# Moving one GpSimd product from beside the last attention's softmax to behind it

## The chip, the cores and the metric

The kernel runs on one core of a Trainium2 chip. The metric is the device time of one launch in microseconds (us). Five engines run their own instruction streams and meet through semaphores: TensorE (PE, with its weight loads shown as PEld), VectorE (DVE), ScalarE (ACT), GpSimd (POOL) and SyncE (SP), which here only issues DMAs.

## The reference, cut to what matters

The network takes 128 nodes of 768 features through four pairs of a graph layer and a feed-forward layer, each added to the running `x`. The part around the change is the end of the first graph layer and the start of the first feed-forward layer:

```
e     = leaky_relu(alpha_s[src] + alpha_d[dst], 0.2)       # second attention layer, one head
alpha = softmax of e over the edges that end in a node
x     = x + (sum over edges of alpha * h[src]) + b2
n     = layernorm(x)
comb  = top-2 softmax of n @ gate_w + gate_b               # 8 experts
feats = two features of a tridiagonal Green function of n @ v_w + v_b
y_e   = gelu(n @ w1[e] + b1[e]) @ w2[e] + b2[e]
x     = x + sum_e comb[e] * y_e + bk_scale * (clip(feats) @ out_w + out_b)
```

The kernel handles `b2`, `out_w` and `out_b` as eleven rows of 768: eight expert biases, two rows of `out_w`, one `out_b`. The last three are multiplied by `bk_scale`, the first eight by one, in a single product of 11 x 768 elements. A matmul with the eleven columns of `comb` (eight shares, two features, a one) then adds them all to the feed-forward result.

## The kernel before, in words

Everything is in 32-bit floats with the nodes on the 128 partitions. Weights stream through a ring of eight SBUF slots, loaded by SP; small rows are loaded by POOL's and ACT's own DMA queues. Nothing is scheduled automatically: each engine's program is written out by hand in one function, and an engine runs it strictly in that order, stopping at each `wait_ge(semaphore, value)`.

The first graph layer has eight attention heads, numbered 0 to 7. The second graph attention layer is treated as head 8, "the last attention". Its steps, in order of time:

- DVE computes the source and target scores of each node and signals `alpha_ready` 9 (L939).
- PE turns the source scores into a row (L1536), then fills its time with edge sums, `sum_edges(range(14, 29))` (L1569), which belong to a later layer.
- DVE's `head_softmax` (L824 to L834) adds the scores, applies the leaky ReLU, takes the row maximum; ACT takes the exponential (L550); DVE multiplies by the edge counts with a row sum (L831, reads the two SBUF tiles `att` and `count`), takes the reciprocal (L833) and divides (L834). That last step signals `attn_ready` 9.
- PE transposes the attention (L1542), ACT copies it out of PSUM (L518), PE multiplies it with the features (L1639), DVE adds the residual and collects the layernorm statistics (L952, L746, L766, L767).
- POOL takes the inverse root of the variance (L402), DVE uses it at the gate (L774).

POOL prepares the feed-forward layer meanwhile. When `alpha_ready` reaches 9 and its two loads (`bk_scale` into `g1`, the eleven rows into `g2`) have landed, it clears `g3` (L461), waits for that, multiplies `g2` by `g1` into `g3` (L462) and signals `tail_ready`. Then it fills constants: the start `state` of the Green function (L463 to L470), a column of `comb` (L471), padding of `lin` (L472), and `combT` (L473). DVE waits for the constants (`bk_const`) at the gate; PE waits for `tail_ready` before the matmul with the eleven rows (L1702); POOL itself waits for it before it reloads `g1` (L477). `g3` and `g4` were DVE scratch in the score steps, which is why the clearing waits for `alpha_ready` 9.

Of the kernel before, what the change touches and what calls it, by code (L numbers as in the profile page):

```python
# [18 lines left out]
ALU = mybir.AluOpType  # L19
# [81 lines left out]
def build(nc, a, out):  # L101

    ctx = ExitStack()
    with ctx:
        def sb(name, shape, dt=F32):
            return ctx.enter_context(nc.sbuf_tensor(name, shape, dt))

        def sem(name):
            return ctx.enter_context(nc.semaphore(name))
# [7 lines left out]
        g1 = sb("g1", [P, D])  # L117
        g2 = sb("g2", [P, D])
        g3 = sb("g3", [P, D])
# [82 lines left out]
        S = {}  # L202

        def s(name):

            if name not in S:
                S[name] = sem(name)
            return S[name]
# [36 lines left out]
        def cell(name, n=1):  # L245

            if name not in cell_at:
                cell_at[name] = sum(w for _, w in cell_at.values()), n
            lo, w = cell_at[name]
            assert w == n and lo + n <= 128  # L250
            return cells[:, lo:lo + n]
# [143 lines left out]
        def _(pool):  # L395
            def link(ins):
                chained(pool, "pool_step", ins)

            def inverse_root(k, root=rstd[:], of=var[:], half=mhalf):

                pool.wait_ge(s("var_ready"), k)
                pool.tensor_tensor(root, of, half, ALU.pow).then_inc(s("rstd_ready"), 1)  # L402
# [33 lines left out]
            def load_row(dst, name, n=D):  # L436
                pool.dma_start(dst, broadcast_row(a[name], n)).then_inc(s("in_" + name), 16)
# [21 lines left out]
            pool.wait_ge(s("spec_in"), 32)  # L459
            pool.wait_ge(S["alpha_ready"], 9)  # L460
            link(pool.memset(g3[:], 0.0))  # L461
            pool.tensor_tensor(g3[0:11, :], g2[0:11, :], g1[0:11, :], ALU.mult).then_inc(s("tail_ready"), 1)  # L462
            link(pool.memset(state, 0.0))  # L463
            for d in range(2):

# [5 lines left out]
            pool.memset(comb[:, 10:11], 1.0).then_inc(s("bk_const"), 1)  # L471
            pool.memset(lin[:, E0 + 1:E0 + 7], -BIG).then_inc(s("bk_const"), 1)  # L472
            pool.memset(combT[:], 0.0).then_inc(s("bk_const"), 1)  # L473
            inverse_root(2)
            load_row(avec[:], "l1_b1", 2 * D)
            pool.wait_ge(s("tail_ready"), 1)
# [1695 lines left out]
```

## Time and profile before

| | |
|---|---|
| median of 3 runs | 352.17 us (351.64 to 352.48) |
| the profiled execution | 351.26 us |
| its span, first to last instruction | 349.4 us |
| granted TensorE clock in the span | 1.00 |
| PE, DVE, ACT, POOL busy | 97%, 51%, 19%, 11% of the span |
| last attention, from POOL's clearing to the end of the softmax | 150.6 to 154.1 us |

Times in the rows are microseconds from the start of the span unless a column says ns. A matmul's end is modelled by the profiler, so a busy PE is not necessarily one at its peak. "Idle before, releaser" in brackets is how long the engine stood still ahead of a row and which instruction ended that.

### The profile page before, as it was taken

Reading aid. Unit: us, or ns where it says so; the run is one execution under the profiler, and the core shown is the slowest. Engines: PE = TensorE matmul, PEld = TensorE weight load, DVE = VectorE, ACT = ScalarE, POOL = GpSimd, SP = SyncE. Lnnn points to the kernel's source line nnn. Section 1 sums busy time; section 2 is a strip of 40 time slices with the busy share of each in tenths; the row PEclk is TensorE's granted clock in tenths of the full one; section 3 lists DMA queues with packets and bytes.
Section 4 is the critical chain, followed back from the end, with each engine's and each line's share of the span. In section 5 each row is a group of like instructions: output and inputs, shape, how many; then the busy total and the mean of one; then the engine's idle time right before and its main releaser. Section 6 shows DMA issues by size and latency. Waiting matters only on the chain.

```text
span 349.4 us, 4172 instructions
## 1 busy us (share of the span) xinstructions
PE 339.2 (97%) x1581; PEld 215.3 (62%) x1585; DVE 178.2 (51%) x534; ACT 67.8 (19%) x157; POOL 38.8 (11%) x64
## 2 busy tenths in 40 slices
PE   7999999999999999989999999999999999999997
PEld 3565656565656666546555655576646698966754
DVE  4946345666747485566773753542852501172431
ACT  2002011010101111102110331014314412073120
POOL 4900000020000000232022000021230100000000
PEclk9999999999999999999999999999999999999999
DMA  8999999999882858998999667576725800000001
GB/s 285 428 374 429 430 411 419 425 423 364 319 317 91 325 218 336 427 387 307 395 428 385 258 252 267 176 276 237 270 64 234 305 12 0 2 0 3 0 0 45
DMA packets 10501, 90.18 MB, mean 258 GB/s; under 512 B 2169, under 2 KB 2822, under 8 KB 6386
## 3 DMA queue, kind: packets, MB, share of 16 engines
q1 hardware_dynamic: 8238, 84.91, 61.5%
q0 software_dynamic: 848, 3.61, 3.0%
q10 hardware_dynamic: 1396, 1.40, 1.2%
q8 instruction: 12, 0.20, 0.2%
q14 instruction: 7, 0.06, 0.1%
HBM read 89.53 MB, written 0.39 MB: 257 GB/s over the span
## 4 chain that ended last, share of the span: by engine, by line
PE 87%; DVE 6%; DMA 3%; issue 1%; SPq 1%; ACT 0%; POOL 0%; DVEq 0%
PE ps L1562 16%; PE ps L1528 15%; PE ps L1507 7%; PE ps L1951 7%; PE ps L1754 5%; PE ps L1735 4%; DMA ring<-in_gat_w 3%; PE ps L1550 3%; PE ps L1628 2%; PE ps L2063 2%; PE ps L2022 2%; PE ps L2083 2%; PE ps L1868 2%; PE ps L1984 1%; PE ps L1650 1%; PE ps L1439 1%
## 5 line engine op out<-in xcount | busy, mean ns | idle before, releaser
L1528 PE MATMUL ps<-ring,xT 128*128 128x512 f32 (+1 forms) x168 | 56.7, 486 | 0.5 <-DMA ring<-in_gat_w 0.5
L1562 PE MATMUL ps<-ring,h 128*128 128x512 f32 (+1 forms) x168 | 55.6, 486 | 0.0
L1562 PEld LDWEIGHTS ps<-ring,h 128*128 128x128 f32 x168 | 31.2, 190 | 21.9 <-issue 20.1
L1528 PEld LDWEIGHTS ps<-ring,xT 128*128 128x128 f32 x168 | 30.9, 191 | 19.6 <-issue 16.6
L812 DVE CUSTOM_DVE_ANT_0 g<-h,avec 128x768 f32<-128x768 f32 x8 | 7.7, 958 | 35.3 <-ACT h L518 21.8
L518 ACT ACTIVATE h<-ps 128x768 f32<-128x768 f32 (+6 forms) x24 | 13.8, 576 | 60.2 <-PE ps L1528 16.2
L1507 PE MATMUL ps<-ring,xT 128*128 128x512 f32 (+1 forms) x72 | 24.1, 488 | 0.1
L904 DVE TENSOR_SCALAR ring<-ring,idxb,ewb 128x128 bf16<-128x128 bf16 x99 | 22.5, 305 | 0.0
L1507 PEld LDWEIGHTS ps<-ring,xT 128*128 128x128 f32 x72 | 13.4, 190 | 9.3 <-issue 8.4
L402 POOL TENSOR_TENSOR rstd<-var,mhalf 128x1 f32<-128x1 f32 x8 | 4.7, 583 | 118.1 <-DVE var L1392 53.4
L1754 PE MATMUL ps<-ring,h 128*128 128x512 f32 (+1 forms) x48 | 16.4, 492 | 0.0
L1951 PE MATMUL ps<-g,ring 128*128 128x128 f32 x144 | 16.4, 275 | 0.0
L1951 PEld LDWEIGHTS ps<-g,ring 128*128 128x128 f32 x144 | 16.2, 192 | 0.0
L1735 PE MATMUL ps<-ring,xT 128*128 128x384 f32 x48 | 16.1, 488 | 0.0
L518 ACT ACTIVATE xT<-ps 128x256 f32<-128x256 f32 x18 | 6.9, 383 | 33.0 <-PE ps L1455 22.7
L559 ACT ACTIVATE g<-g 128x768 f32<-128x768 f32 x8 | 6.7, 842 | 33.4 <-DVE g L846 33.4
L1439 PE MATMUL ps<-shiftm 128*128 128x512 bf16 x35 | 10.2, 425 | 2.7 <-POOL shiftm L408 2.1
L550 ACT ACTIVATE att<-att,soft 128x128 f32<-128x128 f32 x9 | 3.6, 401 | 47.6 <-DVE soft L829 47.6
L1754 PEld LDWEIGHTS ps<-ring,h 128*128 128x128 f32 x48 | 8.8, 190 | 6.1 <-issue 5.6
L1735 PEld LDWEIGHTS ps<-ring,xT 128*128 128x128 f32 x48 | 8.9, 190 | 5.6
L1550 PEld LDWEIGHTS ps<-attnT,h 128*128 128x128 f32 x96 | 12.0, 192 | 0.4
L853 DVE SCALAR_TENSOR_TENSOR h<-g 128x768 f32<-128x768 f32 x8 | 8.9, 1115 | 6.4 <-ACT g L559 6.4
(413 smaller groups left out, 484.7 us busy)
## 6 DMA issues: line engine op xcount, KB each, us to landing
ring<-in_gat_w SPq DMA_DIRECT2D x15, 2304.0 KB, 11.9
avec<-in_gat_a SPq DMA_DIRECT2D x9, 768.0 KB, 10.0
ring<-in_l_w SPq DMA_DIRECT2D x3, 2304.0 KB, 18.5
ring<-in_gat_w SPq DMA_DIRECT2D x6, 384.0 KB, 5.7
ring<-in_l_w SPq DMA_DIRECT2D x2, 1152.0 KB, 12.5
ring<-in_l1f_w1a SPq DMA_DIRECT2D x1, 2304.0 KB, 12.5
ring<-in_l1f_w1b SPq DMA_DIRECT2D x1, 2304.0 KB, 10.8
ring<-in_l1f_w2a SPq DMA_DIRECT2D x1, 2304.0 KB, 14.6
```

Of the source, the lines that this page charges most:

```text
L518: return nc.scalar.activation(dst, src, ACT.Copy)
L812: link(nc.vector.tensor_tensor_reduce(g3[:], hp, avec[:, 0:D], 1.0, 0.0, ALU.mult, ALU.add, alpha[:, par, 0:1]))
L853: nc.vector.scalar_tensor_tensor(out=h2[:, par * D:(par + 1) * D], in0=g2[:], scalar=-1.0, in1=g1[:], op0=ALU.add, op1=ALU.max).then_inc(S ...
L904: last_ = nc.vector.tensor_scalar(oh_src[:, 1 + k, e, :], iotab, idxb[:, 1, e:e + 1], ewb[:, k, e:e + 1], ALU.is_equal, ALU.mult)
L1439: mm(bank(spare), some[:, 0:P], some[:, 0:WIN], start=True, stop=True)
L1507: last = mm(ps[:, at + lo:at + hi], xT[:, c, :], w[:, c, lo:hi], start=(c == 0), stop=(c == C - 1))
L1528: last = mm(ps[:, at + lo:at + hi], xT[:, c, :], w[:, c, lo:hi], start=(c == 0), stop=(c == C - 1))
L1550: last = mm(ps[:, 6 * WIN + c * P:6 * WIN + (c + 1) * P], h1[:, par * D + c * P:par * D + (c + 1) * P], attnT[:, par, :], start=True, stop ...
L1562: last = mm(ps[:, 4 * WIN + lo:4 * WIN + hi], h2[:, par * D + c * P:par * D + (c + 1) * P], w[:, c, lo:hi], start=(n == 0 and c == 0), sto ...
L1735: last_ = mm(bank(g, H0), xT[:, c, :], weights[:, c, lo:lo + H0], start=(c == 0), stop=(c == C - 1))
L1754: last_ = mm(ps[:, lo:hi], h2[:, g * H0 + c * P:g * H0 + (c + 1) * P], weights[:, 3 * (g % 2) + c, lo:hi], start=False, stop=(g == 3 and c ...
L1951: last_ = mm(to, weights[:, c, o * P:(o + 1) * P], operand(c), start=(c == 0), stop=(c == chunks - 1))
```

## The change

The product leaves its place behind the clearing of `g3` and stands behind the last constant, with a new wait for `attn_ready` 9, the signal of the last attention's final softmax step. Everything else is the same, in the same order.

```
--- before.py
+++ after.py
@@ -459,7 +459,6 @@
             pool.wait_ge(s("spec_in"), 32)
             pool.wait_ge(S["alpha_ready"], 9)
             link(pool.memset(g3[:], 0.0))
-            pool.tensor_tensor(g3[0:11, :], g2[0:11, :], g1[0:11, :], ALU.mult).then_inc(s("tail_ready"), 1)
             link(pool.memset(state, 0.0))
             for d in range(2):
 
@@ -471,6 +470,8 @@
             pool.memset(comb[:, 10:11], 1.0).then_inc(s("bk_const"), 1)
             pool.memset(lin[:, E0 + 1:E0 + 7], -BIG).then_inc(s("bk_const"), 1)
             pool.memset(combT[:], 0.0).then_inc(s("bk_const"), 1)
+            pool.wait_ge(S["attn_ready"], 9)
+            pool.tensor_tensor(g3[0:11, :], g2[0:11, :], g1[0:11, :], ALU.mult).then_inc(s("tail_ready"), 1)
             inverse_root(2)
             load_row(avec[:], "l1_b1", 2 * D)
             pool.wait_ge(s("tail_ready"), 1)
```

POOL's instructions from the clearing of `g3` to the first load behind it, in the kernel before (`h2` holds `state`; in brackets the semaphores that the instruction waits for):

```order
L461 MEMSET g3 128x768 [waits alpha_ready,spec_in]
L462 TENSOR_TENSOR g3<-g2,g1 11x768 [waits pool_step]
L463 MEMSET h2 128x32
L467 MEMSET h2 128x2 [waits pool_step]
L471 MEMSET comb 128x1
L472 MEMSET lin 128x6
L473 MEMSET combT 128x128
L402 TENSOR_TENSOR rstd<-var,mhalf2 128x1 [waits var_ready]
L437 DMA avec<-in_l1_b1 128x1536
```

Seven more small fills of `h2` (L468 to L470 and L467 to L470 again) stand behind the L467 row and are left out here. The product comes second, with all the fills behind it. The same stretch of POOL's program in the changed kernel, where lines up to the product are one lower and later ones one higher:

```order
L461 MEMSET g3 128x768 [waits alpha_ready,spec_in]
L462 MEMSET h2 128x32 [waits pool_step]
L466 MEMSET h2 128x2 [waits pool_step]
L470 MEMSET comb 128x1
L471 MEMSET lin 128x6
L472 MEMSET combT 128x128
L474 TENSOR_TENSOR g3<-g2,g1 11x768 [waits attn_ready]
L402 TENSOR_TENSOR rstd<-var,mhalf2 128x1 [waits var_ready]
L437 DMA avec<-in_l1_b1 128x1536
```

The product moved behind twelve fills, waits for the end of the softmax instead of for the clearing, and now stands directly ahead of the inverse root. No other engine's order changes.

## Rows read from the trace of the kernel before

**Rows 1.** The page: busy time (share of the span) and instructions of each engine.
```profile
PE 339.2 (97%) x1581; PEld 215.3 (62%) x1585; DVE 178.2 (51%) x534; ACT 67.8 (19%) x157; POOL 38.8 (11%) x64
```
**Rows 2.** Chain of waits, the last attention: start us, us, what.
```profile
150.57 0.34 PE ps L1536
...
151.00 0.36 DVE att L824
...
151.71 0.30 DVE soft L829
...
152.03 0.41 ACT att L550
...
152.46 1.03 DVE att L831
...
153.73 0.37 DVE att L834
...
154.14 0.34 PE ps L1542
```
**Rows 3.** Instructions of single lines: count, ns min/median/max, first to last start, shape.
```profile
L824 DVE SCALAR_TENSOR_TENSOR att<-ps,alpha,absent x9: 332/340/352, 21.5 to 151.0; 128x128 f32<-128x128 f32 x9
L831 DVE CUSTOM_DVE_ANT_0 att<-att,count x9: 291/291/1028, 23.0 to 152.5; 128x128 f32<-128x128 f32 x9
L834 DVE TENSOR_SCALAR att<-att,soft x9: 286/286/356, 23.5 to 153.7; 128x128 f32<-128x128 f32 x9
L853 DVE SCALAR_TENSOR_TENSOR h<-g x8: 952/958/2223, 33.2 to 140.2; 128x768 f32<-128x768 f32 x8
```
**Rows 4.** POOL in order of time: start us, us, what, [idle before <-releaser].
```profile
75.55 1.80 POOL L449 TENSOR_TENSOR xb<-x,row 128x768 f32<-128x768 f32 x1 [28.32 <-DMA bias<-in_fc_b]
...
150.63 0.75 POOL L461 MEMSET g<- 128x768 f32 x1 [7.19 <-DVE alpha L939]
151.47 1.87 POOL L462 TENSOR_TENSOR g<-g 11x768 f32<-11x768 f32 x1
153.29 0.11 POOL L463 MEMSET h<- 128x32 f32 x1
...
153.81 0.20 POOL L473 MEMSET combT<- 128x128 f32 x1
158.79 0.68 POOL L402 TENSOR_TENSOR rstd<-var,mhalf 128x1 f32<-128x1 f32 x1 [4.78 <-DVE var L767]
...
160.07 0.54 POOL L477 DMA_DIRECT2D g<-in_l_b  x1
```
**Rows 5.** DVE in order of time, one row of head 2 and the stretch after the softmax.
```profile
75.94 2.22 DVE L853 SCALAR_TENSOR_TENSOR h<-g 128x768 f32<-128x768 f32 x1 [0.91 <-ACT g L559]
...
156.07 0.69 DVE L952 TENSOR_TENSOR x<-ps,xb 128x512 f32<-128x512 f32 x1 [1.99 <-PE ps L1639]
...
158.55 0.15 DVE L767 TENSOR_SCALAR var<-mv 128x1 f32<-128x1 f32 x1
158.62 0.74 DVE L769 TENSOR_SCALAR xn<-x,mv 128x384 f32<-128x384 f32 x2
159.78 0.42 DVE L789 COPY xT<-ps 128x256 f32<-128x256 f32 x1 [0.42 <-PE ps L1455]
161.61 0.23 DVE L774 SCALAR_TENSOR_TENSOR lin<-ps,rstd,rows 128x9 f32<-128x9 f32 x1 [1.40 <-PE ps L1654]
```
**Rows 6.** PE in order of time.
```profile
150.73 2.60 PE L1569 MATMUL ps<-ring 128*128 128x384 bf16 x15
154.14 0.33 PE L1542 MATMUL ps<-shiftm,att 128*128 128x128 f32 x1 [0.81 <-DVE att L834]
...
176.63 1.56 PE L1702 MATMUL ps<-g,combT 128*128 128x512 f32 x4
```
**Rows 7.** Whom PE waited for from 150 us on: us in total, times, longest; first and last of nine.
```profile
PE ps L1542 <- DVE att L834: 0.8, 1, 0.8
...
PE ps L1826 <- DVE g L1222: 0.2, 1, 0.2
```
**Rows 8.** SP's DMA issues in order of time, and one load's KB and us from issue to landing.
```profile
160.35 0.49 SPq L352 DMA_DIRECT2D ring<-in_l_wu  x1
160.89 1.07 SPq L352 DMA_DIRECT2D ring<-in_l1f_w2a  x1
...
ring<-in_l1f_w2a SPq DMA_DIRECT2D x1, 2304.0 KB, 14.6
```

More of the change, by code:

```diff
@@ L461, in _ @@
             link(pool.memset(g3[:], 0.0))
-            pool.tensor_tensor(g3[0:11, :], g2[0:11, :], g1[0:11, :], ALU.mult).then_inc(s("tail_ready"), 1)
             link(pool.memset(state, 0.0))
@@ L473, in _ @@
             pool.memset(combT[:], 0.0).then_inc(s("bk_const"), 1)
+            pool.wait_ge(S["attn_ready"], 9)
+            pool.tensor_tensor(g3[0:11, :], g2[0:11, :], g1[0:11, :], ALU.mult).then_inc(s("tail_ready"), 1)
             inverse_root(2)
```

## The prediction

> **What bounds the kernel now.** I read the page's busy shares first: PE is busy for 97% of the span [rows 1], so only time that PE stands still, or work that it need not do, can come off. Then I read whom PE waited for behind the place of the change: the view lists nine waits from 150 us on, and the longest of all is PE's transposition of the last attention standing 0.81 us for the final step of the softmax [rows 6, 7]. No DMA is among the nine. Third, the chain of waits around it: from PE's score row at 150.57 to the transposition at 154.14 it runs through DVE and ACT, one softmax step after another, and one step stands out: L831 with 1.03 us, longer than any of its neighbours of 0.30 to 0.41 us [rows 2]. Fourth, that line by itself: of nine executions, one per head, minimum and median are 291 ns and the maximum is 1028 ns, so the step is normally 0.29 us and only this last one is long [rows 3].
>
> Fifth, who else runs then: POOL's product L462 runs from 151.47 to about 153.34, and POOL's next instruction starts at 153.29 [rows 4]. L831 starts at 152.46, in the middle of it, and ends at 153.49, 0.2 us after POOL has gone on. Taking 0.29 us off that end gives 153.20: the step looks as if it did its work only once the product was through. The trace has a second such pair. In head 2, POOL's 1.80 us sum L449 starts at 75.55; DVE's L853, median 0.958 us, starts at 75.94 and takes 2.22 us, the maximum of its eight [rows 3 to 5]. Its end, 78.16, less 0.96 is 77.20, again within 0.15 us of the end of POOL's instruction (77.35). Both DVE steps read two SBUF tiles. So a two-input POOL instruction under way makes such a DVE step stand until it ends. The Trainium skill says the same of the port that both engines use ("SBUF — State Buffer", section "SBUF: two separate sides"): it is a lock, held for a whole instruction by whichever starts first. The two pairs agree with it.
>
> **The change part by part.** *Removed from beside the softmax: the product.* L831 returns to 0.291 us, which saves 1.028 - 0.291 = 0.737 us. L834, median 286 ns, took 356 ns in this head, while POOL filled `combT` from 153.81 to 154.01 [rows 3, 4]; that fill moves to before L831, so another 0.070 us goes. Sum on the chain: 0.807 us.
>
> *What is late next.* PE fills the wait with fifteen edge-sum matmuls, which end at 150.73 + 2.60 = 153.33 [rows 6]. The softmax now ends at 154.10 - 0.81 = 153.29, and 0.04 us pass from there to PE's start [rows 2], so the transposition starts at 153.33. Softmax and edge sums end together, and PE's standing of 0.81 us is used up almost to the last hundredth. A larger gain is not to be had here; I take 0.80.
>
> *Moved earlier: the fills.* They took from 153.29 to 154.01, 0.72 us [rows 4]; they now start where the product did and run from 151.47 to 152.19, beside the end of L827, L829 and ACT's exponential. For a fill beside a softmax step the rows give two bounds. L824 ran beside the last 0.4 us of the 0.75 us clearing L461 and stayed within its usual 332 to 352 ns, a price of 0; L834 beside the `combT` fill paid 0.07 [rows 3, 4]. From below, nothing can be gained. From above, if a fill held DVE as the product did, L829 (start 151.71) would stand until 152.19, 0.48 us. The row nearest to it is L824, so I take 0. By the rule named above the value would be 0 for L827 too: it says that two SBUF inputs conflict only with a POOL instruction that reads SBUF, and a fill reads none.
>
> *Moved later: the product.* Its new wait ends with the softmax at 153.29. POOL's answer to a DVE signal is read from L402: the variance ends at 158.70, POOL starts at 158.79, 0.09 us [rows 4, 5]. So the product starts at 153.38 and, at the 1.80 us of L449 or the 1.87 of L462, ends between 155.18 and 155.25. DVE has nothing to do in that time: after the softmax it stands 1.99 us for the attention's matmul and takes up the residual L952 at 156.07, which becomes 155.27 [rows 5]. The product just fits into the gap. If it overran it by a little, L952 would have to be held for it to matter; it reads one PSUM and one SBUF operand, and no row shows such a step beside a POOL product. Bounds: 0, and 0.2 us for an overrun that I can't exclude; I take 0, since the gap holds it by the rows.
>
> *What is queued behind the waiting product on POOL.* The inverse root L402, whose input comes at 158.70 - 0.80 = 157.90, 2.7 us after the product ends; then two loads, the second of which needs `tail_ready` and was issued at 160.07 [rows 4]. `tail_ready` is otherwise waited for by PE at 176.63 [rows 6], about 20 us later. None becomes late. DVE's wait for the constants at the gate, 161.61, is met 1.8 us earlier than before.
>
> *Does the gain last to the end?* From L1542 on PE, ACT and DVE hand on to each other, and the edge sums and the warming matmuls stand behind L1639 in PE's order, so all shift together. What doesn't shift is data under way. The unit of the ring that PE needs next, just ahead of the matmul at 176.63 [rows 6], has its last part issued at 160.35, ahead of a load issued at 160.89 that has wholly landed 14.6 us later, at 175.5 [rows 8]; that later load is 2304 KB, so its own transfer takes most of those microseconds, and the unit before it lands well ahead. No wait of PE behind 150 us is for a DMA [rows 7]. I count no loss.
>
> Sum: 351.26 - 0.80 = 350.46 us for the profiled execution (its span 349.40 becomes 348.60, with 1.86 around it). The median of the three runs, 352.17, is 0.91 above that execution; the same saving gives **351.37 us**, 0.23% less.
>
> **The rivals.**
>
> *The fills hold the softmax instead.* L829 stands until 152.19 and the chain loses 0.48 of the 0.80: 352.17 - 0.32 = 351.85. For it speaks only L834's 0.07; against it L824 beside the clearing.
>
> *The gain is hidden or doesn't come.* Either the product isn't what stretches L831, or a load that doesn't move takes the gain back further on: 352.17. Against the first speaks the second pair in head 2; against the second the nine waits without a DMA. One execution can't show how much the loads of the first heads vary, so some chance stays.
>
> *Slower: the product misses its gap.* The lock would work the other way round: if the product started after 155.27, DVE could be first, and POOL would stand while DVE goes through residual, statistics, centring and the copy of the transposed rows without a long pause, until 160.20 - 0.80 = 159.40 [rows 5]. The product would end at 161.27, the inverse root at 161.95 instead of the 158.67 it should have, and the gate step L774, due at 160.81, would start 1.14 us late. 0.80 is gained, 1.14 lost: 352.17 + 0.34 = 352.51. It decides only if POOL's answer takes 1.9 us instead of 0.09, or the product takes twice its 1.87. Nothing in the rows shows either.
>
> **How the numbers follow.** Forecast 351.37: 0.80. Fills hold the softmax, 351.85: 0.08. No gain, 352.17: 0.09. Missed gap, 352.51: 0.03. Some 0.2% (0.70 us) is what a measurement of this kernel can tell from no change, and the three runs lie 0.84 us apart. A true saving of 0.80 stands just beyond that bound, so I give two thirds of the forecast's 0.80 to faster (0.53) and a quarter to a third to the same (0.25). The two middle rivals, 0.17 together, lie within the bound, less 0.01 for scatter: same 0.25 + 0.16 = 0.41. Slower by more: 0.03 of scatter from these cases and 0.03 for the missed gap, whose lockout may well last longer than I counted: 0.06. The likeliest case with half the runs' spread gives 350.95 to 351.8; to the low side I allow a little more scatter, to 350.7, and to the high side I go to the no-gain case and a little beyond, 352.3, which leaves out the missed gap.
>
> **What would show it.** In the profile after, L831 has a maximum near 291 ns and L834 one near 286; PE stands less than 0.1 us ahead of L1542; the product starts near 153.4 and ends before L952 starts near 155.3, and L952 keeps its 0.69 us; every row from there on stands 0.8 us earlier. A long L829 or L827 would show the fills at fault; an L831 that is still long, the whole reading; a PE wait for a DMA that wasn't there, a gain given back; a late L402, the missed gap.

## The result and the profile after

The changed kernel takes 351.10 us (median of 21 runs, 350.51 to 352.48) against 351.76 us of before (21 runs, 351.28 to 352.76): ratio 0.9979, 95% interval 0.9971 to 0.9986, so by the ratio 0.74 us less (0.49 to 1.02); the two medians lie 0.66 us apart. 0.80 us less were forecast. Timed again beside later experiments, it came to 0.9989 (0.9978 to 0.9999) and 0.9974 (0.9965 to 0.9983).

In the changed kernel, DVE and PE lines behind the change carry a number one higher: L832 is L831 of [rows 3], L835 is L834, L854 is L853, L1543 is L1542. First the softmax steps and the other step that the prediction found long, by line (count, ns min/median/max, first to last start):

```profile
L832 DVE CUSTOM_DVE_ANT_0 att<-att,count x9: 291/291/293, 23.5 to 153.0; 128x128 f32<-128x128 f32 x9
L835 DVE TENSOR_SCALAR att<-att,soft x9: 285/286/288, 24.0 to 153.5; 128x128 f32<-128x128 f32 x9
L854 DVE SCALAR_TENSOR_TENSOR h<-g x8: 951/958/2514, 33.7 to 140.7; 128x768 f32<-128x768 f32 x8
```

The maximum of 1028 ns has become 293, that of 356 has become 288. L854, which nothing was done about, still has one long execution. The chain of waits through the same stretch (start us, us, what) answers to [rows 2]:

```profile
151.09 0.32 PE ps L1537
151.41 2.44 PE ps L1570 x15
...
153.86 0.34 PE ps L1543
...
154.22 0.29 ACT attnT L519
...
154.55 1.56 PE ps L1640 x4
```

The softmax has left the chain: it now runs through PE's edge sums, whose end hands over directly to the transposition. PE no longer stands there, where [rows 6] had 0.81 us. From the score row to the transposition the stretch is 153.86 - 151.09 = 2.77 us, before 154.14 - 150.57 = 3.57 [rows 2]: 0.80 us less. From the transposition to the end of the span it is 349.1 - 153.86 = 195.24 us, before 349.4 - 154.14 = 195.26: all of the gain reaches the end. The span of this one execution is only 0.3 us shorter since its score row came 0.52 us later. Two things outside the change make that up. The first score row already came 0.48 us later (20.97 against 20.49), since a load of weights ahead of it took 12.39 us to land against 11.91. Of that, 0.25 had been made up at the score row of 79.87 (before 79.64), and 0.28 were added by the next one at 97.23 (before 96.72): L854 was held longer here than L853 before, and the experiment on the other hold shows what that costs.

POOL in order of time (start us, us, what, [idle before <-releaser]) answers to [rows 4], DVE behind the softmax to [rows 5]:

```profile
151.15 0.74 POOL L461 MEMSET g<- 128x768 f32 x1 [7.19 <-DVE alpha L940]
151.95 0.12 POOL L462 MEMSET h<- 128x32 f32 x1
...
152.47 0.20 POOL L472 MEMSET combT<- 128x128 f32 x1
153.89 1.79 POOL L474 TENSOR_TENSOR g<-g 11x768 f32<-11x768 f32 x1 [1.21 <-DVE att L835]
158.50 0.68 POOL L402 TENSOR_TENSOR rstd<-var,mhalf 128x1 f32<-128x1 f32 x1 [2.82 <-DVE var L768]
```

```profile
155.79 0.69 DVE L953 TENSOR_TENSOR x<-ps,xb 128x512 f32<-128x512 f32 x1 [1.99 <-PE ps L1640]
...
161.32 0.23 DVE L775 SCALAR_TENSOR_TENSOR lin<-ps,rstd,rows 128x9 f32<-128x9 f32 x1 [1.40 <-PE ps L1655]
```

The product starts 0.10 us after the softmax, takes 1.79 us and ends at 155.68, 0.11 us ahead of the residual step. The inverse root has waited 2.82 us for its input.

### The profile page after: what moved, and what is told of

Read it like the earlier page. It is cut to its first block, busy times and chain, and to the rows that moved or that the text cites. A ratio compares the mean times of both kernels' runs of the same rounds, so it can differ in the third digit from the quotient of the medians.

```text
span 349.1 us, 4172 instructions
## 1 busy us (share of the span) xinstructions
PE 339.1 (97%) x1581; PEld 215.4 (62%) x1585; DVE 177.6 (51%) x534; ACT 67.8 (19%) x157; POOL 38.8 (11%) x64
## 4 chain that ended last, share of the span: by engine, by line
PE 84%; DVE 9%; DMA 4%; issue 1%; ACT 1%; SPq 1%; POOL 0%; DVEq 0%
PE ps L1529 13%; PE ps L1563 13%; PE ps L1508 7%; PE ps L1952 7%; PE ps L1755 5%; PE ps L1736 4%; DMA ring<-in_gat_w 4%; PE ps L1551 3%; PE ps L1629 2%; PE ps L2064 2%; PE ps L2023 2%; PE ps L2084 2%; PE ps L1869 2%; PE ps L1570 2%; DVE ring L905 1%
## 5 line engine op out<-in xcount | busy, mean ns | idle before, releaser
L905 DVE TENSOR_SCALAR ring<-ring,idxb,ewb 128x128 bf16<-128x128 bf16 x99 | 22.5, 304 | 0.0
L854 DVE SCALAR_TENSOR_TENSOR h<-g 128x768 f32<-128x768 f32 x8 | 9.2, 1152 | 6.4 <-ACT g L560 6.4
```

The costliest lines, as they stand in the source:

```text
L854: nc.vector.scalar_tensor_tensor(out=h2[:, par * D:(par + 1) * D], in0=g2[:], scalar=-1.0, in1=g1[:], op0=ALU.add, op1=ALU.max).then_inc(S ...
L905: last_ = nc.vector.tensor_scalar(oh_src[:, 1 + k, e, :], iotab, idxb[:, 1, e:e + 1], ewb[:, k, e:e + 1], ALU.is_equal, ALU.mult)
```

## Experiments

My theory: an instruction of POOL that reads SBUF holds a DVE step with two SBUF inputs until it ends, and the change moves the only such pair on the chain apart. Rivals: the gain comes from the fills or the order; any POOL instruction holds; the gap behind the softmax was needed.

**The reorder alone.** The product behind the fills, but without the new wait:

```
@@ against the changed kernel
-            pool.wait_ge(S["attn_ready"], 9)
             pool.tensor_tensor(g3[0:11, :], g2[0:11, :], g1[0:11, :], ALU.mult).then_inc(s("tail_ready"), 1)
```

> The changed kernel with the product behind the fills but without its new wait. In the trace after, the last fill ends 0.3 us before the softmax's sum over the row (L831 of before) starts, so the product then starts just ahead of that step. Theory (a two-input product under way holds a two-input VectorE step until it ends): the step takes about 0.3 + 1.8 - 0.3 = 1.6 to 1.8 us instead of 0.29, TensorE waits 1.3 to 1.5 us for the softmax, and the time is 0.5 to 0.7 us above before (ratio about 1.0017). Rival (the gain came from moving the fills out of the softmax, or from the order as such): as fast as the changed kernel, ratio 0.998.

Measured: 352.87 us against 351.97, ratio 1.0036 (1.0017 to 1.0054). DVE's sum step, POOL's product and PE's transposition in time order:

```profile
153.42 1.61 DVE L831 CUSTOM_DVE_ANT_0 att<-att,count 128x128 f32<-128x128 f32 x1 [0.47 <-ACT att L550]
```

```profile
153.08 1.80 POOL L473 TENSOR_TENSOR g<-g 11x768 f32<-11x768 f32 x1
```

```profile
155.61 0.33 PE L1542 MATMUL ps<-shiftm,att 128*128 128x128 f32 x1 [1.33 <-DVE att L834]
```

The product started 0.34 us ahead of the step, the step ended at 155.03, 0.15 us after the product, and PE stood 1.33 us. The mechanism is as the theory had it, and the reorder without the wait is the opposite of a gain. The time, though, is 0.90 us above before by the medians, not 0.5 to 0.7. The twelve executions fall into two groups: seven with a mean granted clock of 1.00, 352.14 to 353.02 us, median 352.58, which is 0.61 above before and as expected; and five with 0.994 or 0.995, 353.92 to 355.27. The profile is of one of the five. By stretches (us, busy time and count of PE, PEld, DVE, ACT, POOL, then the granted clock, DMA share, GB/s):

```profile
151.50:155.60 4.10, 2.78 (x17) 1.52 (x16) 3.30 (x8) 0.40 (x1) 3.18 (x14) 1.00 1.00 360
155.60:158.00 2.40, 2.02 (x4) 0.82 (x5) 0.00 (x0) 0.28 (x1) 0.00 (x0) 0.71 1.02 430
158.00:160.00 2.00, 2.00 (x7) 1.02 (x6) 1.70 (x3) 0.00 (x0) 0.00 (x0) 0.50 0.25 100
160.00:162.00 2.00, 1.95 (x10) 0.89 (x10) 1.45 (x6) 0.00 (x0) 1.02 (x2) 1.00 0.36 117
```

Right behind the stand the granted clock is down to half, 1.2 of 2.4 GHz, for some 3 us. That called for an experiment of its own, the last one below.

**The wait alone.** The product in its old place, with the new wait, so that the fills come behind both:

```
@@ against the kernel before
             link(pool.memset(g3[:], 0.0))
+            pool.wait_ge(S["attn_ready"], 9)
             pool.tensor_tensor(g3[0:11, :], g2[0:11, :], g1[0:11, :], ALU.mult).then_inc(s("tail_ready"), 1)
```

> The kernel before with the new wait put in front of the product in its old place, so that the fills come after it, behind the softmax. Theory: only the product's place in time counts; the sum step takes 0.29 us, the final softmax step 0.29 us, and the time is that of the changed kernel, 0.7 to 0.8 us below before (ratio about 0.998). The fills end some 2.6 us after the softmax, 3 us before the gate needs them. Rival (the fills ahead matter): the fills now run beside the residual's steps or come late, and part of the gain is lost: ratio 0.999 or above.

Measured: 351.15 us, ratio 0.9975 (0.9966 to 0.9984). The sum step, then POOL's product and last fill:

```profile
153.36 0.29 DVE L832 CUSTOM_DVE_ANT_0 att<-att,count 128x128 f32<-128x128 f32 x1 [0.47 <-ACT att L551]
```

```profile
154.33 1.79 POOL L463 TENSOR_TENSOR g<-g 11x768 f32<-11x768 f32 x1 [2.06 <-DVE att L835]
...
156.59 0.20 POOL L474 MEMSET combT<- 128x128 f32 x1
```

The same gain. The wait does it all; where the fills stand is worth nothing that can be measured.

**Clears in place of the product.** The clearing of `g3` four times:

```
@@ against the changed kernel
             link(pool.memset(g3[:], 0.0))
+            link(pool.memset(g3[:], 0.0))
+            link(pool.memset(g3[:], 0.0))
+            link(pool.memset(g3[:], 0.0))
```

> The changed kernel with the clearing of g3 done four times in place of once, so that GpSimd writes without reading anything from the clearing's start to the end of the softmax, about 3.2 us. Theory (only an instruction that reads SBUF holds a two-input step): the sum step stays at 0.29 us, the division L834 takes up to 0.75 us if a fill holds it as the combT fill seemed to do with 0.07; the time is within 0.1 us of the changed kernel, or up to 0.5 above it by L834. Rival (any GpSimd instruction on its way holds the step): the sum step takes up to 0.29 + 0.75 = 1.04 us and the time is that of before, ratio about 1.000.

Measured: 351.86 us, ratio 0.9993 (0.9981 to 1.0004). The sum step (L835 here) and the division (L838 here), then POOL's third and fourth clear:

```profile
152.78 0.29 DVE L835 CUSTOM_DVE_ANT_0 att<-att,count 128x128 f32<-128x128 f32 x1 [0.47 <-ACT att L554]
...
153.32 0.84 DVE L838 TENSOR_SCALAR att<-att,soft 128x128 f32<-128x128 f32 x1
```

```profile
152.55 0.74 POOL L463 MEMSET g<- 128x768 f32 x1
153.34 0.74 POOL L464 MEMSET g<- 128x768 f32 x1
```

The sum step lay wholly inside a clear and kept its 0.29 us: an instruction that only writes does not hold a two-input step. The division, one SBUF tile in and out, met the next clear, recorded as starting 0.02 us later, and took 0.84 us in place of 0.29. That 0.55 us is about the time lost against the changed kernel. By the recorded starts the division was first, so these rows don't show which of two that start together gives way. It ended at 154.16; less its usual 0.29 that is 0.21 us ahead of the end of the clear. The small excess of L834 in [rows 3], 0.07 us, is most likely the same thing at the end of the `combT` fill: 154.09 less 0.29 is again 0.21 us ahead of the end of that fill. The rule of the Trainium skill ("SBUF — State Buffer", section "SBUF: two separate sides") makes just this distinction: a DVE step in a 2-port mode conflicts with any POOL instruction, one with two SBUF inputs only with one that reads SBUF. The rows agree with the second half, and with the first if the division runs in such a mode, which no row shows by itself.

**Copies in place of the product.** Two one-input copies behind the clearing:

```
@@ against the changed kernel
             link(pool.memset(g3[:], 0.0))
+            link(pool.tensor_copy(g4[:], g3[:]))
+            link(pool.tensor_copy(g4[:], g3[:]))
```

> The changed kernel with two GpSimd copies of g3 into g4 (one input, 128 x 768) behind the clearing, where the product stood before. Rows for such a copy are missing; the 128 x 128 copies of 0.28 and 0.33 us at the start give some 0.9 to 1.5 us each, so one of the two is under way when the softmax's sum step starts. Theory (what counts is that the GpSimd instruction reads SBUF, not that it has two inputs): the sum step is held to the end of the copy under way, by 0.2 to 1.2 us, and the time is between that of the changed kernel and 0.5 us above before. Rival (only the two inputs of the product conflict): the sum step stays at 0.29 us, and the time is that of the changed kernel but for what the division step pays, as with the four clears (ratio 0.998 to 0.9995).

Measured: 352.10 us, ratio 0.9994 (0.9984 to 1.0004). The sum step (L834 here) and the division (L837 here), then POOL's two copies:

```profile
153.47 0.92 DVE L834 CUSTOM_DVE_ANT_0 att<-att,count 128x128 f32<-128x128 f32 x1 [0.47 <-ACT att L553]
...
154.64 0.48 DVE L837 TENSOR_SCALAR att<-att,soft 128x128 f32<-128x128 f32 x1
```

```profile
152.46 0.91 POOL L462 COPY g<-g 128x768 f32<-128x768 f32 x1
153.43 0.83 POOL L463 COPY g<-g 128x768 f32<-128x768 f32 x1
```

The sum step started 0.04 us after the second copy and ended at 154.39, 0.13 us after it: held for 0.63 us. So one input read by POOL is enough. The division again ended behind the `combT` fill, 0.19 us late. Sum and division together lose 0.82 us, what the change had gained, and the time is that of before.

**The product later still**, in the middle of DVE's residual and statistics:

```
@@ against the changed kernel
-            pool.wait_ge(S["attn_ready"], 9)
+            pool.wait_ge(s("rows_ps"), 1)
             pool.tensor_tensor(g3[0:11, :], g2[0:11, :], g1[0:11, :], ALU.mult).then_inc(s("tail_ready"), 1)
```

> The changed kernel with the product waiting for the first half of the attention's matmul instead of for the softmax, so that it starts together with the residual step L952, runs 1.8 us beside L952, the statistics and the aggregation, and ends about 0.3 us before the variance is ready. Theory (a VectorE step with one SBUF operand, the other in PSUM, or one input only, is not held): L952 stays at 0.69 and 0.41 us, the statistics at 0.69 and 0.43 us, and the time is that of the changed kernel, ratio about 0.998. Rival (the missed gap): L952 or the statistics are held to the product's end or the product is locked out to past the variance; 0.5 to 1.8 us are lost and the ratio is 1.000 to 1.003.

Measured: 351.19 us, ratio 0.9975 (0.9964 to 0.9986). DVE's residual and statistics, and the product:

```profile
156.99 0.69 DVE L953 TENSOR_TENSOR x<-ps,xb 128x512 f32<-128x512 f32 x1 [1.99 <-PE ps L1640]
157.72 0.69 DVE L747 BATCH_NORM_STATS2 stats<-x 128x6 f32<-128x512 f32 x1
158.33 0.41 DVE L953 TENSOR_TENSOR x<-ps,xb 128x256 f32<-128x256 f32 x1
```

```profile
156.97 1.80 POOL L474 TENSOR_TENSOR g<-g 11x768 f32<-11x768 f32 x1 [3.09 <-PE ps L1640]
```

The product started 0.02 us ahead of the residual step and ran beside three DVE steps; none is longer than before, nor is it. A step with one operand in PSUM, and one with a single input as the statistics, go by the product. The gap behind the softmax was not needed.

**Is the other hold worth anything?** L854 of one head still takes 2.5 us. The prediction and the expectations call it head 2; numbered from 0 it is head 3, since the step is the fourth of eight in order of time, and the softmax and the transposition behind it are those of head 4. The instruction beside it, the sum of `x` and the bias row, is moved behind the two loads, where little waits for DVE:

```
@@ against the changed kernel: moved from ahead of the wait for elu_ready 8 to behind the two loads
             pool.dma_start(g2[0:11, :], a["l0_tail"]).then_inc(s("spec_in"), 16)
+            pool.wait_ge(S["small_in"], SMALL)
+            pool.wait_ge(S["x_in"], 16)
+            pool.tensor_tensor(xb[:], x[:], row0[:], ALU.add).then_inc(s("xb_ready"), 1)
```

> The changed kernel with the other two-input GpSimd instruction that holds a VectorE step (the sum of x and the bias row, 1.80 us, beside L853 of head 2) moved behind the two loads ahead of the clearing, where VectorE stands still. Theory (a hold costs only where TensorE waits for the held step): L853 is back at 0.96 us in all heads, and the time stays within 0.15 us of the changed kernel, since TensorE in head 2 and 3 works on without a visible stand. Rival (every hold on VectorE is paid for): 1.3 to 1.5 us less than the changed kernel, ratio to before about 0.994.

> The changed kernel unchanged, timed beside the version with the moved sum on the same chip, since that one's ratio of 0.9961 came from five executions and from another set of executions of before than the changed kernel's 0.9979. Both theories of the moved sum expect the changed kernel at a ratio of 0.998 here.

> The changed kernel with the sum of x and the bias row moved, unchanged from its first run. In that run's profile TensorE's transposition in head 3 came 0.10 us earlier than in the changed kernel's profile, counted from the same landing of head 1's weights, because VectorE there arrives just at the end of TensorE's own work when L853 is held. Theory (a hold costs only what TensorE waits for it): 0.1 us below the changed kernel, ratio to before about 0.9976. Rival (the hold in head 2 costs more in most executions, since its length depends on when the bias row lands): 0.4 to 0.7 us below the changed kernel, ratio about 0.996.

> The changed kernel once more, since its two ratios so far, 0.9979 and 0.9989, differ by as much as the moved sum is thought to bring. Expected 0.998 to 0.999, with some executions above 351.4 us, as 14 of 33 so far.

> The moved sum once more, beside it. Its lowest time so far, 350.56, is that of the changed kernel, 350.51, but none of its 12 executions is above 351.4. Theory (the hold in head 2 costs only in executions in which VectorE is late there): the same lowest time within 0.15 us, few or no executions above 351.4, ratio 0.996 to 0.9975. Rival (chance of two small sets of executions): as scattered as the changed kernel, ratio 0.998.

Measured, ratio to before with its interval: the moved sum 0.9961 (0.9948 to 0.9974), then, each time beside the changed kernel, 0.9970 (0.9959 to 0.9981) with the changed kernel at 0.9989 (0.9978 to 0.9999), and 0.9965 (0.9952 to 0.9977) with it at 0.9974 (0.9965 to 0.9983). L854 by line, then the sum in its new place and the DVE step beside it there:

```profile
L854 DVE SCALAR_TENSOR_TENSOR h<-g x8: 951/959/959, 33.7 to 140.4; 128x768 f32<-128x768 f32 x8
```

```profile
143.67 1.82 POOL L457 TENSOR_TENSOR xb<-x,row 128x768 f32<-128x768 f32 x1
```

```profile
144.09 1.45 DVE L924 TENSOR_SCALAR cells<-cells 128x14 f32<-128x14 f32 x1
```

The hold of L854 is gone, 1.55 us of DVE's time in that execution. In its new place the sum holds another step: L924 takes 1.45 us, 0.17 in the changed kernel. That costs nothing, since DVE stands still behind it and the stand shrinks from 3.19 to 1.92 us.

What the old hold cost can be read from the profiles. In the changed kernel's own profile the held step is on the chain of waits, which runs from it through the softmax to PE's transposition in head 4:

```profile
76.17 2.51 DVE h L854
...
85.06 0.30 DVE att L835
...
85.40 0.33 PE ps L1543
```

PE's score row of head 4, that transposition and the score row of head 5, in the changed kernel and then in the first run with the sum moved:

```profile
79.87 0.27 PE L1537 MATMUL ps<-shiftm,alpha 128*128 128x128 f32 x1
...
85.40 0.33 PE L1543 MATMUL ps<-shiftm,att 128*128 128x128 f32 x1
...
97.23 0.27 PE L1537 MATMUL ps<-shiftm,alpha 128*128 128x128 f32 x1
```

```profile
79.88 0.27 PE L1537 MATMUL ps<-shiftm,alpha 128*128 128x128 f32 x1
...
85.14 0.27 PE L1543 MATMUL ps<-shiftm,att 128*128 128x128 f32 x1
...
96.92 0.27 PE L1537 MATMUL ps<-shiftm,alpha 128*128 128x128 f32 x1
```

From score row to score row that is 17.36 against 17.04 us, so in this execution the hold cost 0.32 us (0.27 of them at the transposition, where the expectation of the second run has 0.10). With the sum moved, the softmax of head 4 is done at 83.81 and PE, busy with its own matmuls, takes it up 1.3 us later. DVE can be late by that much for nothing; only the rest of a hold is paid. All thirteen profiles fit (us; behind the step DVE runs twenty small steps, L905, then the softmax):

| profile | the step (L854) | the twenty small steps | PE, score row of head 4 to that of head 5 |
|---|---|---|---|
| moved sum, three profiles | 0.96 | 4.55 | 17.04 |
| four clears, product later, changed kernel (third set) | 1.58 | 4.54 | 17.04 to 17.05 |
| changed kernel (second set) | 2.11 | 4.54 | 17.04 |
| before | 2.22 | 4.54 | 17.08 |
| copies | 2.40 | 4.54 | 17.25 |
| reorder alone | 2.41 | 4.54 | 17.27 |
| changed kernel (first set) | 2.51 | 4.54 | 17.36 |
| reorder with PE kept busy | 0.96 | 6.13 | 17.39 |
| wait alone | 0.96 | 6.17 | 17.44 |

In the last two the sum starts only behind the step and holds the small steps instead. Where it starts, between 75.00 and 77.87 us in these profiles, is set by a load each time: POOL's idle time ahead of it is ended by a DMA.

So the theory of the first expectation holds: a hold costs what TensorE waits for it. Its 0.15 us was too little; up to 0.40 us were paid. The times agree but show less: the medians of all executions are 350.92 (17, moved) and 351.24 (44, changed kernel), the lowest times 350.53 and 350.51. Of the 44, 19 took more than 351.4 us, of the 17 none. But of the wait alone and the product later, which keep the hold, only 4 of 23 did, and in both sets that have the two side by side their intervals overlap. Nor is the hold all that makes an execution long. The profiled one of the product later took 352.20 us and paid nothing for the hold; there PE's score rows of heads 1 and 4 came 0.60 and 0.45 us later than usual, behind loads of the score vectors. No execution of the changed kernel above 351.4 us was profiled, so how much of those is the hold stays open. By its ratios this is the fastest version that was run.

**Does the stand let the clock fall?** The reorder alone again, with PE kept busy:

```
@@ against the reorder alone
+            stay_warm(5, 2)
             turn_attention(8)
```

> The reorder without the wait again, with five idle matmuls (results unused) in front of TensorE's transposition of the last attention, 1.07 us of the 1.33 us in which TensorE stood there. In the first reorder run five of twelve executions had a mean granted clock of 0.994 or 0.995 and took 353.9 to 355.3 us, the other seven 1.00 and 352.1 to 353.0; the profiled one shows the clock at 0.50 for some 3 us right behind the stand. Theory (the stand itself lets the clock fall): no execution falls, the median is 352.4 to 352.7, 0.5 to 0.7 above before, the price of the longer hold alone. Rival (the clock falls for another reason): again some executions at 354 and a median near 352.9.

Measured: 352.69 us, ratio 1.0017 (1.0003 to 1.0031). PE in time order:

```profile
151.84 2.60 PE L1569 MATMUL ps<-ring 128*128 128x384 bf16 x15
154.28 1.24 PE L1439 MATMUL ps<-shiftm 128*128 128x512 bf16 x5
155.77 0.33 PE L1542 MATMUL ps<-shiftm,att 128*128 128x128 f32 x1 [0.25 <-DVE att L834]
```

The sum step is held as long as in the reorder alone (1.61 us in both), but PE stands only 0.25 us, and the mean granted clock is 1.00 in all eleven executions. The median is 0.56 us above before, and that of the spans 0.5 (350.7 against 350.2): the price of the longer hold alone. Three executions took 353.8 to 353.9 us all the same; their spans, 350.7 and 350.8 us, lie within the others' 350.2 to 351.2, so what is long there lies outside the span. This run was on another chip than the reorder alone, so that the busy PE and not the chip kept the clock up is likely, but not shown.

## Why the prediction was right

*The product stretches L831.* Right, and shown from both sides: the wait alone brings the whole gain, a later start of the product relative to the step makes it longer (1.61 us), and an instruction that reads nothing leaves it at 0.29 us. The prediction put it to a "two-input" instruction of POOL; that was too narrow, one input does it too.

*The size.* The sum was 0.737 for L831 and 0.070 for L834, limited to 0.80 by PE's edge sums. The stretch is 0.80 us shorter in the profile and PE hands over at once, as predicted. The time moved by 0.74 us, and 0.80 is within its interval. The forecast time, 351.37, lies 0.27 us above the measured 351.10 mostly because of its base: 352.17 was the median of three executions, 351.76 is that of 21. That the two savings agree to 0.06 us is in part luck, since the hold in head 3 alone moves an execution by 0 to 0.40 us.

*The fills cost nothing beside the softmax.* Right for this kernel, and the price came from the right row: L824, and L831 beside a clear, don't notice a fill. That the step at risk was the division, not the reduction L829 of the rival, the prediction had in hand with L834's 0.07 us but didn't follow up; the four clears show it at 0.55.

*The product fits into the gap.* It ended 0.11 us ahead of L953 where 0.02 to 0.09 was worked out. Its rival, the missed gap, is refuted in its first step: neither the residual nor the statistics hold the product or are held by it. That POOL can be locked out by DVE is right all the same. At the start of the trace of before, a POOL subtraction that needs 0.25 us takes 4.46 beside a DVE comparison of two SBUF tiles:

```profile
7.79 9.07 DVE L804 TENSOR_TENSOR ring<-ring,idxb 128x4224 bf16<-128x4224 bf16 x2
```

```profile
7.99 4.46 POOL L423 TENSOR_TENSOR ew<-ew,ewb 128x33 f32<-128x33 f32 x1
...
17.01 0.25 POOL L425 TENSOR_TENSOR ew<-ew,ewb 128x33 f32<-128x33 f32 x1
```

By the Trainium skill ("VectorE: DVE Perf Modes", section "Why PSUM operands drop a tier") an operand in PSUM keeps a step out of the mode that uses both SBUF read ports. L953, with one operand in PSUM and one in SBUF, took its usual 0.69 us beside the product, which agrees.

*The gain lasts to the end.* Right: 195.24 against 195.26 us behind the transposition, and no DMA wait of PE is new.

*What it did not see* is that the other pair, used only as evidence, has a price in some executions: 0.04 us in the profile of before, 0.32 in that of the changed kernel. It also gave the head as 2 where it is 3; nothing in its sum hangs on that.

## What to carry to other kernels

When one execution of a repeated VectorE step is far above its median, look at what GpSimd has under way when it starts; if taking the step's usual duration off its end leads to about 0.15 us ahead of that instruction's end, it was held, and a wait that sends the GpSimd instruction to VectorE's next pause gives the time back. A hold is paid only as far as it exceeds the lead that VectorE has over the engine waiting for it: in head 3 a hold of 1.15 us cost nothing and one of 1.55 cost 0.32, with a lead of 1.3. Which step can be held depends on both sides. Here steps with two SBUF inputs were held by a GpSimd instruction that reads, not by a fill. The division, one tile from SBUF to SBUF, was held even by a fill; the row maximum beside a fill and the statistics beside the product, one input each, were not. A step with an operand in PSUM was held neither by the product (L953) nor by a sum (the copy L789 kept its 0.42 us beside the sum at 182.11 us in the trace of before). A reorder without the wait can make it worse, since the start of the held step, not the order of the program, decides what meets what.

## What was not expected of the hardware

TensorE stood 1.33 us for the longer hold, and in 5 of 12 executions the mean granted clock fell; in the profiled one it read 0.50 (1.2 in place of 2.4 GHz) for some 3 us behind the stand. The median of those five is 354.34 us, that of the other seven 352.58: the fall cost 1.8 us, three times what the longer hold did. Stands of 0.81 us in the kernel before and 0.84 us with the copies left the clock of all timed executions at 0.999 or above, and with five idle matmuls in the stand it stayed at 1.00 in 11 of 11, on another chip.

POOL's product over 11 partitions took 1.79 to 1.87 us, its sums over 128 partitions 1.80 to 1.82, and up to 2.06 where they started beside a DVE step, with the same 768 elements in each partition: eleven partitions took as long as 128.
